# AdaLN and mixture-of-experts kernel: six tiles of h turned by TensorE in the first phase, and a fourth conditioning gather ahead of the norm factors

### What does this kernel compute?

```python
w = cond_weights[conditions]                  # 32 blocks out of 200, 64 x 64 each
g = einsum('bct,bcd->bdt', x, w)              # x: 32 x 64 x 512 float32, 2048 rows in all
h = g * rsqrt(mean(g * g, -1) + 1e-6) * rms_weight
probs = softmax(h @ router_w)                 # 8 experts
topv, topi = top_k(probs, 2); topv /= sum(topv)
moe = sum over the two experts of topv * ((silu(h @ w_gate[e]) * (h @ w_up[e])) @ w_down[e])
shared = (silu(h @ sw_gate) * (h @ sw_up)) @ sw_down
out = x + moe + shared                        # D = 512, F = 256
```

### What does the change do?

TensorE turns tiles 5, 7, 9, 11, 13 and 15 of h (eight float16 transposes each, into one bank of PSUM) instead of a DMA transpose. ACT lifts tiles 5, 9 and 13 from PSUM to `hT`, DVE tiles 7, 11 and 15; each transpose after the first waits for the lift of the one before, since all use the bank `pT`, and the first waits until the shared weight scale, whose fold and spread use the same bank, is done. The fold of the shared expert's maxima moves from pair 4 to pair 3 on PE, the spread from pair 5 to pair 3. GpSimd issues the gather of pair 3 before the first norm factors, and every later gather one pair earlier. The stores of h to DRAM wait for h themselves.

```diff
--- before.py
+++ after.py
@@ -93,6 +93,7 @@
         cw = sb("cw", [P, NT, C])
         bd = sb("bd", [P, 8, P])
         ident = sb("ident", [P, P])
+        ident16 = sb("ident16", [P, P], F16)
 
         scratch = cw[:, :, :].rearrange("p i c -> p (i c)")
 
@@ -191,6 +192,7 @@
         pT = psum("pT")
         pL = psum("pL")
         pC = [psum("pC0"), psum("pC1"), pY[0], pY[1], pG[0], pG[1]]
+        pCross = pT[:, :].bitcast(F16).rearrange("p (c t) -> p c t", t=P)
         pLogits = pL[:, 0:NT * E]
         pRank = pL[:, NT * E:2 * NT * E]
         pCount = pL[:, 2 * NT * E:2 * NT * E + E]
@@ -250,6 +252,8 @@
         scales_ready = sem("scales_ready")
         gathered = [sem(f"gathered{s}") for s in range(RING)]
         turned = [sem(f"turned{s}") for s in range(RING)]
+        ident_ready = sem("ident_ready")
+        h_crossed = sem("h_crossed")
         gu_ready = sem("gu_ready")
         silu_ready = sem("silu_ready")
         a_ready = sem("a_ready")
@@ -305,6 +309,18 @@
 
             return i < 12
 
+        def crossed_by_pe(i):
+
+            return i % 2 == 1 and i >= 5
+
+        def crossed(i):
+
+            return (i - 3) // 2
+
+        def cross_lifted_by_act(i):
+
+            return i % 4 == 1
+
         def scales_of(t):
 
             return min((t - R0) // LEAST + 1, E)
@@ -392,6 +408,7 @@
 
             def store_h(b):
 
+                sp.wait_ge(h_ready, 2 * b + 2)
                 source = h_early[:, 2 * b:2 * b + 2, :] if 2 * b < HE else h[:, 2 * b - HE:2 * b - HE + 2, :]
                 sp.dma_start(h_rows[b * 2 * P:(b + 1) * 2 * P, :].rearrange("(i p) t -> p i t", p=P), source
                              ).then_inc(early_stored if 2 * b < HE else h_stored, 16)
@@ -448,7 +465,8 @@
                 sp.wait_ge(x_loaded[b - 2], 16)
                 load_x(b)
             for i in range(NT):
-                turn_h(i)
+                if not crossed_by_pe(i):
+                    turn_h(i)
             for b in range(HE // 2, NP):
                 store_h(b)
             for b in range(HE // 2):
@@ -541,11 +559,12 @@
             gather_cond(0)
             gather_cond(1)
             gather_cond(2)
+            gather_cond(3)
             pool.wait_ge(cleared, 4)
             for b in range(NP):
                 norm_factors(b)
-                if b + 3 < NP:
-                    gather_cond(b + 3)
+                if b + 4 < NP:
+                    gather_cond(b + 4)
                 if b >= 4:
                     constants(b - 4)
 
@@ -731,13 +750,21 @@
                                        ALU.mult, ALU.subtract).then_inc(dn_lo_ready, 1)
 
             small_widest()
+            v.tensor_copy(ident16[:, :], ident[:, :]).then_inc(ident_ready, 1)
             diagonals(0)
             split_router()
             diagonals(1)
             diagonals(2)
+            def lift_cross(i):
+
+                dve.wait_ge(h_crossed, crossed(i))
+                v.tensor_copy(hT[:, i], pCross).then_inc(h_turned[i], 16)
+
             for b in range(NP):
                 for i in (2 * b, 2 * b + 1):
                     h_low(i)
+                if b >= 4 and not cross_lifted_by_act(2 * b - 3):
+                    lift_cross(2 * b - 3)
                 if b + 3 < NP:
                     diagonals(b + 3)
                 if b == 1:
@@ -752,6 +779,7 @@
                 if b == 6:
                     gate_up_low(0, 2)
                     gate_up_low(0, 3)
+            lift_cross(2 * NP - 1)
             down_low(0)
 
             def wide(ap):
@@ -1019,6 +1047,11 @@
                     act.wait_ge(scattered[s], 16 * ((t - R0) // RING))
                 sc.activation(y[:, s, :], pY[t % 2][:, :], ACT.Copy, scale=y_scale[:, t:t + 1]).then_inc(y_ready, 1)
 
+            def lift_cross(i):
+
+                act.wait_ge(h_crossed, crossed(i))
+                sc.activation(hT[:, i], pCross, ACT.Copy).then_inc(h_turned[i], 16)
+
             act.wait_ge(small_loaded, 32)
             sc.activation(unread[:, :], rms[:, 0:1], ACT.Silu)
             weight_sums(0, 0)
@@ -1031,6 +1064,8 @@
                         normalise(i)
                 if b == 1:
                     weight_sums(0, 1)
+                if b >= 4 and cross_lifted_by_act(2 * b - 3):
+                    lift_cross(2 * b - 3)
                 if b == 5:
                     gate_up_high(0, 0)
                     gate_up_high(0, 1)
@@ -1094,6 +1129,18 @@
                     pe.wait_ge(h_ready, i - 5)
                 t_.matmul(pC[i % 6][:, :], bd[:, i % 8, :], x_all[:, i, :], start=True, stop=True).then_inc(cond_done, 1)
 
+            def cross(i):
+
+                pe.wait_ge(h_ready, i + 1)
+                if crossed(i) == 1:
+                    pe.wait_ge(ident_ready, 1)
+                    pe.wait_ge(wscale_ready, 1)
+                else:
+                    pe.wait_ge(h_turned[i - 2], 16)
+                for c in range(2 * DC):
+                    ins = t_.transpose(pCross[:, c, :], h_tile(i)[:, c * P:(c + 1) * P], ident16[:, :])
+                ins.then_inc(h_crossed, 1)
+
             def route(i):
 
                 pe.wait_ge(h_turned[i], 16)
@@ -1217,13 +1264,17 @@
             for b in range(NP):
                 for i in (2 * b, 2 * b + 1):
                     condition(i)
+                if b == 3:
+                    fold(0)
+                if b >= 4:
+                    cross(2 * b - 3)
                 if b >= 3:
                     route_pair(b - 3)
-                if b == 4:
-                    fold(0)
-                if b == 5:
+                if b == 3:
                     spread(0)
+            cross(2 * NP - 3)
             route_pair(5)
+            cross(2 * NP - 1)
 
             e = [0] * (N + 1)
             for t in range(N + 2):
```

### What does the profiler show before the change?

How to read it: one execution, slowest core, us unless ns; L and a number is a source line. 1 busy time by engine, 2 the same in 40 slices (tenths; PEclk the granted TensorE clock), 3 DMA queues, 4 the chain that set the end, 5 groups by cost and what they waited for, 6 DMA issues and landing times.

```text
span 355.5 us, 5557 instructions
## 1 busy us (share of the span) xinstructions
PE 280.9 (79%) x1418; PEld 136.4 (38%) x1418; DVE 222.9 (63%) x654; ACT 176.9 (50%) x358; POOL 137.6 (39%) x149
## 2 busy tenths in 40 slices
PE   1647978876749771999989699999999899999350
PEld 0213434433314330454545244544454455444110
DVE  3245666897953861577877567776634344458897
ACT  1368653444451633576575656766544344435510
POOL 4486310151420721344444344445555322208640
PEclk9989679888978995799999899999999999999855
DMA  6979799394734388697979969986999997499935
GB/s 225 322 202 149 122 165 348 146 402 173 194 81 83 61 227 193 164 271 179 278 190 272 167 174 296 168 189 161 207 224 231 297 239 179 63 347 378 386 143 215
DMA packets 91901, 75.65 MB, mean 213 GB/s; under 512 B 70746, under 2 KB 70746, under 8 KB 91872
## 3 DMA queue, kind: packets, MB, share of 16 engines
q1 hardware_dynamic: 85120, 57.98, 63.4%
q0 software_dynamic: 6752, 17.31, 17.4%
HBM read 41.72 MB, written 20.71 MB: 176 GB/s over the span
## 4 chain that ended last, share of the span: by engine, by line
PE 37%; DVE 21%; DMA 19%; issue 9%; ACT 7%; SPq 4%; POOL 2%; ACTq 0%; DVEq 0%; POOLq 0%
PE pG L1129 21%; PE pY L1159 11%; DMA stage<-in_L_ffn_w_down_dram 9%; DVE stage L898 4%; DMA ring<-h_rows,from_rows 3%; DMA cw<-in_L_cond_weights_dram,cond_idx 3%; DMA ring<-ring 2%; PE pC L1095 2%; DVE a L858 2%; DVE amax L861 2%; PE pT L1141 2%; SPq L410 2%; DMA W<-W 1%; ACT aT L1009 1%; DVE W L721 1%
## 5 line engine op out<-in xcount | busy, mean ns | idle before, releaser
L1129 PE MATMUL pG<-W,ring 128*128 (+1 forms) x564 | 133.8, 389 | 4.7 <-issue 3.7
L1159 PE MATMUL pY<-W,aT 128*128 (+1 forms) x330 | 87.3, 404 | 28.6 <-DVE aT L875 27.9
L1129 PEld LDWEIGHTS pG<-W,ring 128*128 128x128 f16 x564 | 56.7, 101 | 64.5 <-issue 10.8
L570 POOL DMA_INDIRECT y_rows<-y,to_rows x39 | 39.5, 1013 | 102.4 <-ACT y L1020 102.4
L1159 PEld LDWEIGHTS pY<-W,aT 128*128 128x128 f16 x330 | 32.2, 101 | 70.4 <-issue 27.2
L875 DVE TENSOR_TENSOR aT<-pT,aT 128x256 f16<-128x256 f32 x55 | 23.3, 424 | 52.8 <-ACT aT L1009 52.3
L1020 ACT ACTIVATE y<-pY,y_scale 128x512 f32<-128x512 f32 x47 | 32.2, 685 | 37.5 <-PE pY L1159 36.1
L563 POOL DMA_INDIRECT ring<-h_rows,from_rows x39 | 42.3, 1084 | 18.8 <-issue 18.8
L1002 ACT ACTIVATE a_scaled<-a,r 128x256 f32<-128x256 f32 x55 | 27.6, 502 | 23.3 <-DVE r L865 22.8
L858 DVE SCALAR_TENSOR_TENSOR a<-pG,h,silu 128x256 f32<-128x256 f32 x39 | 18.8, 481 | 28.9 <-ACT silu L995 28.8
L995 ACT ACTIVATE silu<-pG,h 128x256 f32<-128x256 f32 x39 | 18.3, 470 | 34.6 <-PE pG L1129 34.6
(11 more groups left out here) (175 smaller groups left out, 291.3 us busy)
## 6 DMA issues: line engine op xcount, KB each, us to landing
W<-y_rows SPq DMA_DIRECT2D x16, 512.0 KB, 7.5
W<-in_x_dram SPq DMA_DIRECT2D x8, 512.0 KB, 4.7
stage<-in_L_ffn_w_gate_dram SPq DMA_DIRECT2D x8, 512.0 KB, 4.4
stage<-in_L_ffn_w_up_dram SPq DMA_DIRECT2D x8, 512.0 KB, 6.1
stage<-in_L_ffn_w_down_dram SPq DMA_DIRECT2D x8, 512.0 KB, 7.4
out_dram<-stage SPq DMA_DIRECT2D x16, 256.0 KB, 2.0
h_rows<-W SPq DMA_DIRECT2D x5, 512.0 KB, 5.8
base<-y SPq DMA_DIRECT2D x8, 256.0 KB, 4.4
```

The lines of the kernel that those rows point to most:

```text
L570: g_.indirect_dma_start(out=y_rows, out_offset=IndirectOffsetOnAxis(ap=to_rows[:, t - R0:t - R0 + 1], axis=0), in_=y[:, t % RING, :], in_o ...
L1129: ins = t_.matmul(pG[t % 2][:, :].rearrange("p (m f) -> p m f", m=2), rows_of(t)[:, u * DC + c, :], gu_chunk(W[:, e, w, 0:GU], c), start=( ...
L1159: ins = t_.matmul(pY[t % 2][:, :], aT[:, t % 2, u, c * P:(c + 1) * P], W[:, e, w, GU + c * D:GU + (c + 1) * D], start=(c == 0 and m == 0), ...
```

### What were the times without the change?

| | |
|---|---|
| three runs | 357.45, 354.15, 362.54 us |
| median | 357.45 us |
| profiled execution | 357.34 us, its span 355.5 us |
| PE, DVE, ACT, POOL busy | 280.9, 222.9, 176.9, 137.6 us |
| granted TensorE clock, mean of the span | 0.904 |
| stretch 12 to 25 us | PE busy 8.28 us, granted clock 0.97, DMA share 0.87 |
| stretch 25 to 37 us | PE busy 9.39 us, granted clock 0.89, DMA share 0.97 |
| stretch 37 to 48 us | PE busy 8.91 us, granted clock 0.69, DMA share 0.64 |

### Did it help?

The edit cost 3.5% of the run time.

The changed kernel takes 369.05 us (median of 4 runs, 365.6 to 371.95) against 357.23 us for the kernel before, remeasured beside it: ratio 1.035, 95% interval 1.0276 to 1.0424. It is slower by 11.8 us. Single runs of one kernel spread by 2 to 3%; the medians keep all of them, while the ratios leave out those more than 1.5% above the fastest.

The account below looks back on a forecast made before the run. The chain before the first expert step was taken to set the end: 357.4 us plus 13 us delay of the first gate/up product minus 2 us given back makes 368.5 us, range 358 to 377.

Parts of the forecast that it names:

- The extra gather's gain: Before the first expert step: pair 3 starts near 21.5 instead of 24.76 us, but the spread keeps pair 4 at 28.57.
- The first turn waits for the weight scale: TensorE's first transpose waits for DVE's scale behind pair 3's low halves, near 36 us; pair 5 starts near 37.5.
- Tile 9's turn waits for DVE's lift of tile 7: Lift behind pair 5's low halves: 2.8 us plus 1.2 to 1.4; pair 7 starts near 50 instead of 40.68 us.
- The tail behind pair 7: Low halves 5.4 us, then lift and last transposes some 4; first gate/up product near 62 us, 13 us late.
- What is given back: Shorter first gate/up product, six fewer DMA turns with part of PE's 6.7 us waits, freer queues for expert loads: 2 us.
- The strongest way to the other side: Lifts and scale come in time, pair 3's 3 us and 4 us of turn waits are kept: 350.5 us.

Follow-up runs that it names:

- both edits: The changed kernel with the shared weight scale computed right behind the maxima and all six lifts on ACT: 358.48 us, ratio 1.002 to the kernel before.

### Why was the prediction right, and where its terms were off?

The change turned six of the sixteen tiles of h on TensorE instead of by DMA and issued one more gather early. It took the kernel from 357.2 to 369.05 us. The prediction said 368.5 us, because TensorE's program order would get round trips through ACT and DVE. In the changed kernel three turns waited 5.15, 4.14 and 4.66 us for steps that stood late in DVE's list. That is the main cause, and it is shown: with all turns put back to DMA and the rest of the change kept, the kernel took 356.04 us; with every turn left on TensorE but the weight scale computed one pair earlier and all lifts moved to ACT, it took 358.48 us, against 357.9 us of the kernel before. By the medians, then, 10.6 of the 11.8 us come from where those releases stand in the lists. The price of the added transposes and copies by themselves was not isolated: 358.48 lies 2.4 us above 356.04, but in that kernel TensorE still waited 3.26 and 1.47 us for two of ACT's lifts.

**The extra gather's gain is swallowed.** The forecast had pair 3 near 21.5 us, the spread near 29 and pair 4 as before. Measured: pair 3 at 21.14, the spread at 28.18, pair 4 at 28.70 (28.57 before). Right. The kernel before with the early gather alone took 354.71 us, 0.9968 of its neighbour with an interval from 0.9919 to 1.0016, so at most a small gain was there to be had.

**The first turn waits for the weight scale.** The forecast counted pair 3's low halves 2.8 us behind pair 4's product, then diagonals and the scale, near 36 us, and pair 5 near 37.5. The mechanism was right: TensorE sat idle for 5.15 us and was released by the scale's row factors, and moving that one DVE step up brought 6.9 us. The size was off: pair 5 started at 39.12, 1.6 us later. The term that was too small is pair 4's product, taken at 1.96 us; the step that was missed is the clock. Between pair 3 and pair 4 TensorE had only the fold, 24 small router products and the spread from 23.1 to 28.7 us; the rows then show pair 4's product (four instructions) in 3.78 us, where the kernel before took 1.96. In the stretch of 25 to 37 us the granted clock was 0.67 after the change and 0.89 before it. Of the two levels, 1.2 and 2.4 GHz, pairs 4, 5 and 7 ran at the lower (3.78, 3.76, 3.76 us) and pair 6 at the upper (1.96 us). Here a long wait cost more than its length, as it also slowed what came behind it: with the weight scale one pair earlier the 5.15 us wait was gone and pair 5's product took 1.96 us. The lower clock at pair 4 alone did no harm: with all turns by DMA pair 4 took 3.78 us too, yet the products of pairs 4 to 7 together took 10.3 us there, 10.7 in the kernel before and 13.3 in the changed one. With the scale earlier and all lifts on ACT, pairs 5, 6 and 7 took 1.96 us each, and the first gate/up product came 12.4 us earlier, although TensorE's idle time in the stretch shrank by only 8.5. The Trainium skill, "TensorE: Matmul & The Clock Gate", section "What's actually happening", has the array at 1.2 GHz when idle and 2.4 GHz when busy; the two lengths of the same product agree with that.

**Tile 9's turn waits for DVE's lift of tile 7.** Forecast: behind pair 5's low halves, which need pair 6's product, so pair 7 near 50 us. Measured: the lift at 49.08, 4.14 us idle, pair 7 at 51.39. The mechanism was right; the start was 1.4 us late, inherited from pair 5. Moving all lifts to ACT took this wait away and brought pair 7 to 47.17 us, but the kernel only to 366.18 us: ACT then held the last three turns for 1.39, 3.26 and 1.47 us. A lift was sized too long: 1.2 to 1.4 us, from float32 rows with two inputs of 0.70 us per 512 elements. DVE's copy of 1024 float16 elements out of PSUM took 0.68 us, ACT's 1.02. The Trainium skill, "VectorE: DVE Perf Modes", section "Why PSUM operands drop a tier", has an operand in PSUM cap DVE at its two-fold mode, and at the single one for float32; 0.68 us for 1024 float16 against 0.70 for 512 float32 elements fits that. Pair 5's low halves were sized too short: 2.8 us behind pair 6's product, which ended at 45.76; they ended 3.4 us behind it, at 49.16. The two errors about cancelled.

**The tail behind pair 7.** Forecast: 5.4 us to the last low halves, then some 4 us of lift, turns and lift; the first gate/up product near 62 us, 13 us late. Measured: 5.4 us (55.15 to 60.54), then 3.8 to 64.37 us, 15.8 us late. These two parts were right; the sum of delays was 2.8 us short. Pair 7 started 1.4 us late. The forecast gave no length for its product: 50, 5.4 and 4 leave 2.6 us of the 62, and it took 3.76 at the lower clock. The rest is rounding, as 62 is 13.4 us behind 48.58 and not 13.

**What is given back.** Forecast: 2 us, from a faster first product, fewer DMA turns and freer queues for the expert loads. Measured: 4.0 us (15.8 late at the first product, 11.8 at the end), and not there. The first product took 3.92 instead of 4.17 us, 0.25 less. From the last step of the expert order to the first routed gate/up product both kernels took 38.1 us, so freer DMA queues brought nothing. The first routed product of the kernel before:

```profile
106.21 4.37 PE L1129 MATMUL pG<-W,ring 128*128 x12 [3.72 <-issue]
```

and of the changed one:

```profile
121.75 4.22 PE L1176 MATMUL pG<-W,ring 128*128 x12 [3.73 <-issue]
```

It is still 15.5 us late. What comes back comes in the routed steps. These are issues of the experts' down weights, the first, the fourth, the sixth and the eighth. Before:

```profile
70.22 0.38 SPq L386 DMA_DIRECT2D stage<-in_L_ffn_w_down_dram  x1
...
130.13 0.50 SPq L386 DMA_DIRECT2D stage<-in_L_ffn_w_down_dram  x1
...
170.67 0.58 SPq L386 DMA_DIRECT2D stage<-in_L_ffn_w_down_dram  x1
...
209.89 0.38 SPq L386 DMA_DIRECT2D stage<-in_L_ffn_w_down_dram  x1
```

After:

```profile
85.77 0.38 SPq L402 DMA_DIRECT2D stage<-in_L_ffn_w_down_dram  x1
...
144.18 0.38 SPq L402 DMA_DIRECT2D stage<-in_L_ffn_w_down_dram  x1
...
181.35 0.38 SPq L402 DMA_DIRECT2D stage<-in_L_ffn_w_down_dram  x1
...
219.84 0.39 SPq L402 DMA_DIRECT2D stage<-in_L_ffn_w_down_dram  x1
```

The delay in these rows is 15.6, 14.1, 10.7 and 10.0 us, so it shrinks while the routed steps run and not before them. It does not seem to be earned by starting late: with the weight scale one pair earlier the first routed product was 8.0 us late and the end 4.2, with both edits 3.3 and 0.6, with the lifts alone on ACT 12.0 and 8.5, and with all turns by DMA 0.0 late and the end 1.8 early. So 1.8 to 3.8 us came back in these kernels too, even where nothing was late. The kernel before has one wait of 9.91 us there (its product at 141.17, for DVE's low half of `aT`), the changed kernel none over 6.8. Whether that wait is the whole of it was not isolated, and single traces differ: from the last of these issues to the end of the span all kernels took between 145.6 and 150.6 us. The two wrong terms, 2.8 us too little delay and 2 us too little given back, nearly cancelled, which is why the total came out 0.5 us off; that closeness is luck.

**The strongest way to the other side** was that lifts and scale come in time, at 350.5 us. With the scale one pair earlier and all lifts on ACT the kernel took 358.48 us, no less than before and 2.4 us more than with all turns by DMA (356.04). So the 6.7 us that TensorE waited for DMA turns in the kernel before turned into time won in no kernel that was measured; one in which the last two lifts come in time as well (waits of 3.26 and 1.47 us) was not built. The Trainium skill, "VectorE: DVE Perf Modes", section "Rules for kernel authors", advises TensorE for a 128 x 128 transpose where a PSUM destination will do. Taken by itself the turn is indeed short here, 0.61 us for eight blocks at the upper clock beside a median of 3.4 us from issue to landing for a DMA turn, so the trace agrees on the engine's side; but it puts two more engines into TensorE's program order, and that is what the time went to.

### What carries over to other kernels?

Before moving work onto an in-order engine, write down for each new wait which engine's list the releaser stands in and what stands ahead of it there: three waits of 4 to 5 us, with the lower clock behind them, are what made this kernel 11.8 us slower in the main, while the same 48 transposes and six copies with earlier releases took 358.48 us, not to be told from the kernel before (ratio 0.9976 to 1.0063). A buffer shared with an earlier stage (here one PSUM bank) is such a wait too, and moving its last reader up one step, a one-line edit, brought back 6.9 us. Moving all releases to one engine trades a wait for that engine's length, so look at both edits together: by the medians they brought 6.9 and 2.9 us alone, the 2.9 within the noise, and 10.6 us together.

### What was not expected of the hardware?

- The clock lengthens what stands behind a wait. A pair's float32 product took 1.96 us or 3.78 us depending on what TensorE had done before, and eight float16 transposes 0.61 or 1.01 us. In the changed kernel the products of pairs 5 and 7, behind waits of 5.15 and 4.14 us, ran at the lower level, and so did pair 4's, behind 5.6 us with small products alone (23.1 to 28.7 us).
- DVE copied 1024 float16 elements out of PSUM in 0.68 us, while ACT took 1.02 us for the same copy (1.07 to 1.13 us for three of the six when it lifted all).
